# Graph attention on one core: adjacency masks turned in pairs as bytes, one Prelu with the largest score as its last column, and one pass for the low halves

## Chip, cores and metric

One core of one Trainium2 chip runs the kernel. The time is the device time of the execution, in microseconds (us); lower is better. TensorE multiplies matrices, VectorE (DVE), ScalarE (ACT) and GpSimd (POOL) work on tiles of 128 partitions, and SyncE (SP) and GpSimd issue DMAs.

## The reference

There are 8 graphs of 2048 nodes with 256 features; an entry of the adjacency is 1 with probability 0.00195.

```python
h = jnp.maximum(_layernorm(x, axis=-1), 0.0)
Wh = jnp.einsum('bnf,fo->bno', h, W)
f1 = Wh @ a1
f2 = Wh @ a2
e = f1[:, :, None] + f2[:, None, :]
e = jnp.where(e >= 0, e, ALPHA * e)            # ALPHA = 0.2
attention = jnp.where(adj > 0, e, -9e15)
attention = jax.nn.softmax(attention, axis=1)  # over i, for each column j
h_prime = jnp.einsum('bij,bjo->bio', attention, Wh)
return x + jax.nn.elu(h_prime)
```

## The kernel before

**Tiling.** A batch has 16 chunks of 128 columns j of its attention matrix, 128 chunks in all. A chunk is held turned, with its 128 columns j on the partitions and the 2048 rows i along them, so that the softmax over i is one pass along a partition. One chunk goes through this line, with `prob` (two buffers, chunk c in buffer c mod 2) as its place:

1. `load_raw` (GpSimd queue) loads the adjacency of two chunks, 2048 x 256 integers, and the DMA turns them into bf16. `make_mask` (VectorE, L684) makes -2^56 where there is no edge, else 0, in `neg`. `transpose_mask` (TensorE, L387) turns it by 16 transposes into the PSUM tile `tp`.
2. `mask_scores` (VectorE, L696) adds the row of f1 (`f1_row`, the same on all partitions) to the turned mask, writes `prob`, and gives the largest value of each partition in `top`.
3. `attention` (ScalarE): a Prelu of the largest value (L519, bias f2) into `most`, the Prelu of the 2048 scores (L521), the negation of `most` into `shift` (L523), and the Exp with bias `shift` and the sum as accumulator (L530). Prelu rises with its argument, so the Prelu of the largest is the largest Prelu.
4. GpSimd's `split_high` makes the reciprocal of the sum (`small_total` L802, `inv` L805) and the f16 high half of the first 1024 rows (L808, `direct`). ScalarE's `split_high_stored` makes that of the other 1024 (L536, `stored`). VectorE's `split_low` makes what the rounding left, in two passes (L710 for `direct`, L715 for `stored`).
5. TensorE multiplies. `direct_blocks` (L453, L455, L460) takes the first 1024 rows of each chunk into eight accumulators of PSUM over a batch. `store_block` (L435 to L437) takes one block of 128 of the other rows at a time, over 8 stored chunks. High times high, high times low and low times high are three matmuls.

**Ahead of it**, 17 chunks early, x is normalised, turned, and multiplied by W. The statistics are L661 and L666 on VectorE; for four chunks at a time `add_eps` (VectorE, L672) adds epsilon to the variance, `root` (GpSimd, L815) takes the power -1/2, and `make_offset` (VectorE, L677) makes the offset. ScalarE takes f1, f2 (L508) and the f16 high part of the value (L512), and VectorE the remainder (`split_v_low`, L702). f1 goes through DRAM to come back as a row. **Behind it**, sums of halves (L558 ScalarE, L726 VectorE), ELU (L575, L579 ScalarE, L731 VectorE), the sum with x by an accumulating DMA of GpSimd's queue (L828) and the store (L347, SP).

**What sets the order.** Every engine has a loop over steps s, written out by hand, and the engines meet by semaphores alone; an engine runs its instructions in order. For step s (chunk s) the order is:

- VectorE: scores of chunk s (L696), statistics (L661, L666, in every fourth step L672), v remainder (L702), small f1 transpose in every fourth step, low passes of chunk s - 1 (L710, L715), offset in every fourth step (L677), mask of chunk s + 2 (L684), ELU (L731), sum of halves (L726).
- ScalarE: f (L508), v (L512), `attention` of chunk s, the turned x (L542), in half of the steps a kept half (L558), in eight of sixteen an ELU's two passes (L575, L579) around the normalised x (L548), last L536.
- GpSimd: `split_high` of chunk s - 1, the sum's DMA, in every second step `load_raw`, in every fourth step `root`.
- TensorE: x times W, a stored block, the mask of chunk s + 1, a turned x, the direct blocks of chunk s - 1.

The steps with an ELU on ScalarE are, within a batch of 16, those at 2, 3, 5, 7, 9, 11, 13 and 15, and VectorE's part of it follows one step later.

Of the kernel before, what the change touches and what calls it, by code (L numbers as in the profile page):

```python
# [11 lines left out]
BF16 = mybir.dt.bfloat16  # L12

# [3 lines left out]
NOT_AN_EDGE = 2.0 ** 56  # L17
# [4 lines left out]
def graph_attention(nc, x, adj, W, a, out):  # L22

# [26 lines left out]
    with ExitStack() as ctx:  # L50
# [34 lines left out]
        spare = stored[:, 1].rearrange("p g h c -> p (g h c)").bitcast(F32).rearrange("p (i c) -> p i c", c=F)  # L85
# [10 lines left out]
        top = sb("top", [P, R], F32)  # L96
        most = sb("most", [P, R], F32)
# [12 lines left out]
        raw_in = [sem(f"raw_in{i}") for i in range(2)]  # L110
# [27 lines left out]
        most_s = sem("most_s")  # L138
# [7 lines left out]
        lo_direct = sem("lo_direct")  # L146
        lo_stored = sem("lo_stored")
# [150 lines left out]

        block = ctx.enter_context(nc.Block())

        @block.sync
        def _(sp):
            def load_x(c):
                if c - RX >= EARLY:
                    sp.wait_ge(xn_ready, c - RX + 1)
# [50 lines left out]
        def _(pe):  # L356
# [508 lines left out]
```

## Time and profile before

| | before |
|---|---|
| median of 3 runs | 1006.8 us (1006.44 to 1007.97) |
| the profiled execution | 1006.23 us, span from first to last instruction 1004.4 us |
| TensorE busy (matmul) | 958.5 us, 95% of the span |
| TensorE weight loads | 835.2 us, 83% |
| ScalarE busy | 929.5 us, 93% |
| VectorE busy | 875.3 us, 87% |
| GpSimd busy | 544.0 us, 54% |
| DMA queue of GpSimd / of SP | 60.4% / 19.6% of 16 engines |
| granted TensorE clock | 0.997 of full speed |

Busy time is the time in which an engine has an instruction under way. Consecutive instructions of an engine overlap by some 0.1 us in the trace, so distances between starts say more than durations. TensorE's matmul ends are modelled, and its busy share is no proof that it sets the pace. Engine names in rows: PE, ACT, DVE, POOL, SP; L12 is line 12 of the kernel.

### The profile page before, as it was taken

What the parts mean: (1) busy time and instruction counts of PE and PEld (TensorE: products, weight loads), DVE (VectorE), ACT (ScalarE), POOL (GpSimd) and SP (SyncE); (2) the same over time, 40 slices, a digit from 0 to 9 for tenths busy, and PEclk for the clock granted to TensorE, in tenths of its full rate; (3) what the DMA queues carried; (4) which work ended last, traced back from release to release, by engine and by line L of the source; (5) the groups of instructions that cost most, each with busy time, mean ns of one, the idle gap of its engine ahead of it and who ended that gap; (6) DMA issues with size and microseconds to landing.
All of it is one profiled execution on the core that took longest, in us unless ns stands there. A gap on an engine that the chain in (4) does not pass through costs nothing. (4 is left out here: it accounts for less than half of the span.)

```text
span 1004.4 us, 23981 instructions
## 1 busy us (share of the span) xinstructions
PE 958.5 (95%) x8988; PEld 835.2 (83%) x8988; DVE 875.3 (87%) x1261; ACT 929.5 (93%) x1472; POOL 544.0 (54%) x574
## 2 busy tenths in 40 slices
PE   8878999999999999999999999999999999999996
PEld 6656888898888888888888888888888888888886
DVE  7799988999899998899988998899988988798763
ACT  3799999999999999999999999999999999998983
POOL 5445543655545655655556565465565554555534
PEclk9999999999999999999999999999999999999999
DMA  9577657889969978888978987888996987889535
GB/s 222 89 100 116 99 100 119 153 152 161 165 115 164 166 141 157 134 160 158 168 132 137 168 156 148 140 152 152 160 168 114 163 148 125 160 116 147 96 73 168
DMA packets 199061, 142.13 MB, mean 142 GB/s; under 512 B 7329, under 2 KB 187809, under 8 KB 198946
## 3 DMA queue, kind: packets, MB, share of 16 engines
q0 software_dynamic: 140160, 81.80, 60.4%
q1 hardware_dynamic: 58786, 58.81, 19.6%
q8 instruction: 72, 1.18, 0.5%
q14 instruction: 43, 0.35, 0.1%
HBM read 176.16 MB, written 16.84 MB: 192 GB/s over the span
## 5 line engine op out<-in xcount | busy, mean ns | idle before, releaser
L696 DVE CUSTOM_DVE_ANT_0 prob<-tp,f_row 128x2048 f32<-128x2048 bf16 x128 | 292.1, 2282 | 10.5 <-DMA f_row<-f_scratch 10.5
L435 PE MATMUL acc_st<-v,stored 128*128 128x256 f16 x992 | 270.2, 272 | 9.2 <-ACT part L558 5.1
L437 PE MATMUL acc_st<-v,stored 128*128 128x256 f16 x992 | 270.3, 273 | 0.0
L436 PE MATMUL acc_st<-v,stored 128*128 128x256 f16 x992 | 270.3, 272 | 0.0
L530 ACT ACTIVATE prob<-prob,shift 128x2048 f32<-128x2048 f32 x128 | 256.5, 2004 | 9.9
L521 ACT ACTIVATE prob<-prob,f 128x2048 f32<-128x2048 f32 x128 | 255.6, 1997 | 0.0
L808 POOL TENSOR_TENSOR direct<-prob,inv 128x1024 f16<-128x1024 f32 x128 | 242.4, 1894 | 10.0
L802 POOL TENSOR_SCALAR small_total<-total 128x1 f32<-128x1 f32 x128 | 28.7, 224 | 401.9 <-ACT prob L530 401.9
L453 PE MATMUL acc<-v,direct 128*128 128x256 f16 x1024 | 231.4, 273 | 4.8 <-ACT z_direct L564 4.8
L455 PE MATMUL acc<-v,direct 128*128 128x256 f16 x1024 | 231.3, 273 | 0.0
L710 DVE SCALAR_TENSOR_TENSOR direct<-prob,inv,direct 128x1024 f16<-128x1024 f32 x128 | 163.1, 1274 | 23.3 <-POOL direct L808 22.3
L715 DVE SCALAR_TENSOR_TENSOR stored<-prob,inv,stored 128x1024 f16<-128x1024 f32 x128 | 163.6, 1278 | 0.0
L536 ACT ACTIVATE stored<-prob,inv 128x1024 f16<-128x1024 f32 x128 | 146.2, 1142 | 17.0 <-POOL inv L805 17.0
L387 PE MATMUL tp<-ident_b,neg 128*128 128x128 bf16 x2048 | 136.1, 220 | 1.9 <-DVE top L696 1.1
L365 PE MATMUL pre<-w_cat,h_t 128*128 128x258 f32 x444 | 120.9, 394 | 14.7 <-ACT h_t L542 14.6
L460 PE MATMUL acc<-v,direct 128*128 128x256 f16 x1024 | 132.7, 273 | 0.0
L387 PEld LDWEIGHTS tp<-ident_b,neg 128*128 128x128 bf16 x2048 | 125.3, 98 | 7.8 <-issue 5.1
L435 PEld LDWEIGHTS acc_st<-v,stored 128*128 128x128 f16 x992 | 96.8, 98 | 27.6 <-issue 14.9
L436 PEld LDWEIGHTS acc_st<-v,stored 128*128 128x128 f16 x992 | 96.9, 98 | 21.5
L453 PEld LDWEIGHTS acc<-v,direct 128*128 128x128 f16 x1024 | 100.3, 98 | 16.9 <-ACT z_direct L564 6.7
L455 PEld LDWEIGHTS acc<-v,direct 128*128 128x128 f16 x1024 | 100.3, 98 | 11.5
L460 PEld LDWEIGHTS acc<-v,direct 128*128 128x128 f16 x1024 | 100.2, 98 | 11.6
(85 smaller groups left out, 1344.6 us busy)
## 6 DMA issues: line engine op xcount, KB each, us to landing
raw<-in_adj POOLq DMA_DIRECT2D x64, 1024.0 KB, 10.0
y<-in_x SPq DMA_DIRECT2D x64, 256.0 KB, 2.9
out<-y SPq DMA_DIRECT2D x64, 256.0 KB, 2.2
y<-elu POOLq DMA_DIRECT2D x56, 256.0 KB, 4.3
x_in<-in_x SPq DMA_DIRECT2D x108, 128.0 KB, 3.7
f_row<-f_scratch SPq DMA_DIRECT2D x31, 256.0 KB, 6.4
stored<-in_x SPq DMA_DIRECT2D x4, 512.0 KB, 5.9
f_scratch<-f_t SPq DMA_DIRECT2D x124, 0.5 KB
```

The lines of the kernel that those rows point to most:

```text
L387: last = nc.tensor.transpose(tp_b[:, m * P:(m + 1) * P], neg[:, c % 2, m, :], ident_b[:])
L435: nc.tensor.matmul(bank[:, 0:FO], p_st[:, 0, rows], v_c[:, 0, :], start=(c == 0), stop=False)
L436: nc.tensor.matmul(bank[:, 0:FO], p_st[:, 0, rows], v_c[:, 1, :], start=False, stop=False)
L437: last = nc.tensor.matmul(bank[:, 0:FO], p_st[:, 1, rows], v_c[:, 0, :], start=False, stop=(c == G - 1))
L453: nc.tensor.matmul(acc[:, m, :], p_d[:, 0, rows], v_c[:, 0, :], start=(j == 0 and m % 2 == 0), stop=False, skip_group_check=True)
L455: nc.tensor.matmul(acc[:, m, :], p_d[:, 0, rows], v_c[:, 1, :], start=False, stop=False, skip_group_check=True)
L460: last = nc.tensor.matmul(acc[:, m, :], p_d[:, 1, rows], v_c[:, 0, :], start=False, stop=(j == C - 1), skip_group_check=True)
L521: nc.scalar.activation(p, p, ACT.Prelu, bias=f2, alpha=ALPHA).then_inc(leaky, 1)
L530: nc.scalar.activation(p, p, ACT.Exp, bias=shift[:, c % R:c % R + 1], accum_out=total[:, c % R:c % R + 1]).then_inc(prob_ready, 1)
L696: nc.vector.tensor_tensor_reduce(out=prob[:, c % 2, :], in0=tp_b, in1=f1_row[:, b % 2, :], scale=1.0, scalar=-3.0e38, op0=ALU.add, op1=ALU ...
L715: nc.vector.scalar_tensor_tensor(out=st[:, 1, :], in0=p[:, HALF:N], scalar=k, in1=st[:, 0, :], op0=ALU.mult, op1=ALU.subtract).then_inc(lo ...
L808: nc.gpsimd.tensor_tensor(direct[:, c % 2, 0, :], p[:, 0:HALF], k.to_broadcast([P, HALF]), ALU.mult).then_inc(hi_direct, 1)
```

## The change

- **Masks.** A pair of chunks now has its adjacency in two loads of half the size: the even rows and the odd rows of each 256, for the 256 columns of the pair (`load_raw`, now one load a step). `make_masks` writes a byte for each entry, 192 where there is no edge. Two bytes side by side are one 16-bit number, and `transpose_masks` turns these, 16 transposes for two chunks. The low byte belongs to one chunk and the high byte to the other, so the two chunks of a pair are the even and the odd columns, and the rows of x are loaded in that order (`x_rows`, `rows_of`), by which two rows of x or of the output that lie together in memory go to one partition.
- **Scores.** `mask_scores` reads the bytes with a step of 2, subtracts f1 (scaled by 2^-48 through the weights of a) and multiplies by -2^48. Its largest value goes to an additional column of `prob`.
- **ScalarE.** One Prelu over 2049 columns; the small Prelu and `top`, `most` go. The negation waits for that Prelu.
- **Low halves.** `direct` and `stored` become one tile `split`, with its slots laid out so that one VectorE instruction over 2 x 1024 elements makes both low halves, after both high ones. One semaphore `lo_ready` for both.
- **Epsilon** is added by GpSimd ahead of its root.

```diff
-        raw = sb("raw", [P, 2, C, 2 * P], BF16)
+        raw = sb("raw", [P, 4, G, 2 * P], BF16)
         neg = sb("neg", [P, 2, C, P], BF16)
+        neg_bytes = neg[:].rearrange("p b m j -> p b (m j)").bitcast(U8).rearrange("p b (t q j) -> p b t q j", t=2, q=G)
-        prob = sb("prob", [P, 2, N], F32)
-        direct = sb("direct", [P, 2, 2, HALF], F16)
-        stored = sb("stored", [P, 2, G, 2, HALF], F16)
+        prob = sb("prob", [P, 2, N + 2], F32)
+        split = sb("split", [P, 4 + 4 * G, HALF], F16)
+        tp_bytes = tp[:].rearrange("p h c -> p (h c)").bitcast(U8).rearrange("p (i t) -> p t i", t=2)
+        def masks_at(s):
+            if s < 0:
+                return [s + 5] if s >= -5 and s < -3 else []
+            return [2, 3] if s == 0 else ([s + 3] if s + 3 < CH else [])
 rows_of:
-            return tensor[b, r:r + 2 * P, :].rearrange("(t p) f -> p t f", p=P)
+            return tensor[b, r:r + 2 * P, :].rearrange("(p t) f -> p t f", p=P)
+        def x_rows(c):
+            b, j = divmod(c, C)
+            q, t = divmod(j, 2)
+            return x[b, 2 * P * q:2 * P * (q + 1), :].rearrange("(p t) f -> t p f", t=2)[t]
 TensorE:
-                wait(pe, scores, c)
+                wait(pe, scores, 2 * pair)
                 for m in range(C):
-                    last = nc.tensor.transpose(tp_b[:, m * P:(m + 1) * P], neg[:, c % 2, m, :], ident_b[:])
+                    last = nc.tensor.transpose(tp_b[:, m * P:(m + 1) * P], neg[:, pair % 2, m % 2 * G + m // 2, :],
+                                               ident_b[:])
-                if chunk(s + 1):
-                    transpose_mask(s + 1)
+                if chunk(s + 1) and s % 2 == 1:
+                    transpose_masks((s + 1) // 2)
 ScalarE:
-                nc.scalar.activation(most[:, c % R:c % R + 1], top[:, c % R:c % R + 1], ACT.Prelu, bias=f2, alpha=ALPHA
-                                     ).then_inc(most_s, 1)
-                nc.scalar.activation(p, p, ACT.Prelu, bias=f2, alpha=ALPHA).then_inc(leaky, 1)
-                act.wait_ge(most_s, c + 1)
-                nc.scalar.activation(shift[:, c % R:c % R + 1], most[:, c % R:c % R + 1], ACT.Copy, scale=-1.0
+                nc.scalar.activation(p_top, p_top, ACT.Prelu, bias=f2, alpha=ALPHA).then_inc(leaky, 1)
+                act.wait_ge(leaky, c + 1)
+                nc.scalar.activation(shift[:, c % R:c % R + 1], prob[:, c % 2, N:N + 1], ACT.Copy, scale=-1.0
                                      ).then_inc(shift_s, 1)
-                act.wait_ge(leaky, c + 1)
                 act.wait_ge(shift_s, c + 1)
 VectorE:
-            def add_eps(g):
-                dve.wait_ge(mv_s, 4 * g + 4)
-                nc.vector.tensor_scalar(var_eps[:, rs], mv[:, rs, 1], EPS, None, ALU.add).then_inc(var_s, 1)
-                dve.wait_ge(raw_in[pair % 2], 16 * (pair // 2 + 1))
-                nc.vector.tensor_scalar(neg[:, c % 2], raw[:, pair % 2, :, c % 2 * P:(c % 2 + 1) * P], 0.0, -NOT_AN_EDGE, ALU.is_le, ALU.mult
-                                        ).then_inc(neg_ready, 1)
+            def make_masks(n):
+                pair, t = divmod(n, 2)
+                dve.wait_ge(raw_in[n % 4], 16 * (n // 4 + 1))
+                wait(dve, tp_ready, pair - 1)
+                nc.vector.tensor_scalar(neg_bytes[:, pair % 2, t], raw[:, n % 4], 0.0, NOT_AN_EDGE,
+                                        ALU.is_le, ALU.mult).then_inc(neg_ready, 1)
                 nc.vector.tensor_tensor_reduce(
-                    out=prob[:, c % 2, :], in0=tp_b, in1=f1_row[:, b % 2, :], scale=1.0, scalar=-3.0e38,
-                    op0=ALU.add, op1=ALU.max, accum_out=top[:, c % R:c % R + 1]).then_inc(scores, 1)
+                    out=prob[:, c % 2, 0:N], in0=tp_bytes[:, c % 2, :], in1=f1_row[:, b % 2, :], scale=-1.0 / F1_SCALE,
+                    scalar=-3.0e38, op0=ALU.subtract, op1=ALU.max, accum_out=prob[:, c % 2, N:N + 1]).then_inc(scores, 1)
                 dve.wait_ge(hi_direct, c + 1)
+                dve.wait_ge(hi_stored, c + 1)
                 wait(dve, direct_done, c - 1)
-                nc.vector.scalar_tensor_tensor(out=direct[:, c % 2, 1, :], in0=p[:, 0:HALF], scalar=k,
-                                               in1=direct[:, c % 2, 0, :], op0=ALU.mult, op1=ALU.subtract
-                                               ).then_inc(lo_direct, 1)
-                dve.wait_ge(hi_stored, c + 1)
-                nc.vector.scalar_tensor_tensor(out=st[:, 1, :], in0=p[:, HALF:N], scalar=k, in1=st[:, 0, :],
-                                               op0=ALU.mult, op1=ALU.subtract).then_inc(lo_stored, 1)
+                nc.vector.scalar_tensor_tensor(
+                    out=split[:, lo_d:lo_s + 1:lo_s - lo_d, :], in0=prob[:, c % 2, 0:N].rearrange("p (h c) -> p h c", h=2),
+                    scalar=inv[:, c % R:c % R + 1], in1=split[:, hi_d:hi_s + 1:hi_s - hi_d, :],
+                    op0=ALU.mult, op1=ALU.subtract).then_inc(lo_ready, 1)
 GpSimd:
-                wait(pool, neg_ready, 2 * pair - 2)
-                nc.gpsimd.dma_start(raw[:, pair % 2], adj[b].rearrange("(c p) j -> p c j", p=P)[
-                    :, :, 2 * P * q:2 * P * (q + 1)]).then_inc(raw_in[pair % 2], 16)
+                wait(pool, neg_ready, n - 3)
+                nc.gpsimd.dma_start(raw[:, n % 4], adj[b].rearrange("(q p t) j -> t p q j", p=P, t=2)[
+                    t, :, :, 2 * P * q:2 * P * (q + 1)]).then_inc(raw_in[n % 4], 16)
             def root(g):
+                pool.wait_ge(mv_s, 4 * g + 4)
+                wait(pool, xn_ready, 4 * g + 4 - RS)
+                nc.gpsimd.tensor_scalar(var_eps[:, rs], mv[:, rs, 1], EPS, None, ALU.add).then_inc(var_s, 1)
                 pool.wait_ge(var_s, g + 1)
-                if s % 2 == 0 and s >= 0 and chunk(s + 4):
-                    load_raw(s // 2 + 2)
+                if s >= -1 and chunk(s + 5):
+                    load_raw(s + 5)
-                if s == -16:
-                    load_raw(0)
-                if s == -12:
-                    load_raw(1)
+                if s in (-16, -15, -12, -11):
+                    load_raw((-16, -15, -12, -11).index(s))
```

## Rows read from the trace of the kernel before

**Rows 1.** Groups: line, engine, operation, tiles, shapes, count | busy us, mean ns | idle us, releaser.

```profile
L387 PE MATMUL tp<-ident_b,neg 128*128 128x128 bf16 x2048 | 136.1, 220 | 1.9 <-DVE top L696 1.1
L684 DVE TENSOR_SCALAR neg<-raw 128x2048 bf16<-128x2048 bf16 x128 | 87.8, 686 | 0.0
...
L802 POOL TENSOR_SCALAR small_total<-total 128x1 f32<-128x1 f32 x128 | 28.7, 224 | 401.9 <-ACT prob L530 401.9
```

**Rows 2.** Waits of ScalarE: us in total, times, longest us.

```profile
ACT f L508 <- PE pre L365: 1.9, 6, 0.4
```

**Rows 3.** Timeline, ScalarE, one batch, the big Prelus: start us, duration us, instruction.

```profile
506.37 2.01 ACT L521 ACTIVATE prob<-prob,f 128x2048 f32<-128x2048 f32 x1
...
514.21 2.01 ACT L521 ACTIVATE prob<-prob,f 128x2048 f32<-128x2048 f32 x1
...
536.87 1.99 ACT L521 ACTIVATE prob<-prob,f 128x2048 f32<-128x2048 f32 x1
...
544.79 1.99 ACT L521 ACTIVATE prob<-prob,f 128x2048 f32<-128x2048 f32 x1
...
552.29 2.00 ACT L521 ACTIVATE prob<-prob,f 128x2048 f32<-128x2048 f32 x1
...
559.18 1.99 ACT L521 ACTIVATE prob<-prob,f 128x2048 f32<-128x2048 f32 x1
...
566.68 1.99 ACT L521 ACTIVATE prob<-prob,f 128x2048 f32<-128x2048 f32 x1
...
573.54 1.99 ACT L521 ACTIVATE prob<-prob,f 128x2048 f32<-128x2048 f32 x1
...
581.40 2.01 ACT L521 ACTIVATE prob<-prob,f 128x2048 f32<-128x2048 f32 x1
...
588.24 2.00 ACT L521 ACTIVATE prob<-prob,f 128x2048 f32<-128x2048 f32 x1
...
625.52 2.01 ACT L521 ACTIVATE prob<-prob,f 128x2048 f32<-128x2048 f32 x1
```

**Rows 4.** Timeline of ScalarE, 554 to 559 us.

```profile
554.18 0.19 ACT L523 ACTIVATE shift<-most 128x1 f32<-128x1 f32 x1
554.46 2.01 ACT L530 ACTIVATE prob<-prob,shift 128x2048 f32<-128x2048 f32 x1
...
558.98 0.29 ACT L519 ACTIVATE most<-top,f 128x1 f32<-128x1 f32 x1
```

**Rows 5.** Timelines of GpSimd and VectorE around two roots.

```profile
149.26 1.03 POOL L815 TENSOR_TENSOR rstd<-var_eps,minus_half 128x4 f32<-128x4 f32 x1
...
538.40 2.13 POOL L815 TENSOR_TENSOR rstd<-var_eps,minus_half 128x4 f32<-128x4 f32 x1
...
538.35 1.28 DVE L715 SCALAR_TENSOR_TENSOR stored<-prob,inv,stored 128x1024 f16<-128x1024 f32 x1
540.56 0.16 DVE L677 SCALAR_TENSOR_TENSOR offset<-mv,rstd 128x4 f32<-128x4 f32 x1 [0.94 <-POOL rstd L815]
```

**Rows 6.** Timelines of GpSimd and VectorE, 566 to 572 us (step 8).

```profile
566.33 1.27 POOL L794 DMA_DIRECT2D raw<-in_adj  x1
567.62 1.53 POOL L815 TENSOR_TENSOR rstd<-var_eps,minus_half 128x4 f32<-128x4 f32 x1
...
566.62 0.42 DVE L702 TENSOR_TENSOR v<-pre,v 128x256 f16<-128x256 f32 x1 [0.21 <-ACT v L512]
566.96 1.28 DVE L710 SCALAR_TENSOR_TENSOR direct<-prob,inv,direct 128x1024 f16<-128x1024 f32 x1
568.15 1.28 DVE L715 SCALAR_TENSOR_TENSOR stored<-prob,inv,stored 128x1024 f16<-128x1024 f32 x1
...
569.42 0.68 DVE L684 TENSOR_SCALAR neg<-raw 128x2048 bf16<-128x2048 bf16 x1
...
571.02 2.28 DVE L696 CUSTOM_DVE_ANT_0 prob<-tp,f_row 128x2048 f32<-128x2048 bf16 x1
```

**Rows 7.** The page's DMA issues: KB each, median us from issue to landing.

```profile
out<-y SPq DMA_DIRECT2D x64, 256.0 KB, 2.2
```

More of the change, by code:

```diff
@@ L16 @@
 EPS = 1e-5
-NOT_AN_EDGE = 2.0 ** 56
+F1_SCALE = 2.0 ** -48
+NOT_AN_EDGE = 192.0
 P_BITS = 14
@@ L107, in graph_attention @@
         tp_b = tp[:].rearrange("p h c -> p (h c)").bitcast(BF16)
+        tp_bytes = tp[:].rearrange("p h c -> p (h c)").bitcast(U8).rearrange("p (i t) -> p t i", t=2)
         acc_banks = acc[:].rearrange("p (h m) o -> p h (m o)", m=2)
-        raw_in = [sem(f"raw_in{i}") for i in range(2)]
+        raw_in = [sem(f"raw_in{i}") for i in range(4)]
         x_in_s = [sem(f"x_in_s{i}") for i in range(RX)]
@@ L181, in f2_col, with direct_slot, stored_slot @@
             return 64 + c % RF
+        def direct_slot(c, low):
+            return (10, 0)[c % 2] + low
+        def stored_slot(c, low):
+            return ((12, 2), (28, 20))[c // G % 2][c % 2] + 2 * (c % G // 2) + low
         def x_buf(c):
@@ L416, in store_block @@
                 group, q = divmod(n, G)
-                pe.wait_ge(lo_stored, G * (group + 1))
+                pe.wait_ge(lo_ready, G * (group + 1))
                 if n > LAST - G:
@@ L431, in store_block @@
                 for c in range(G):
-                    p_st = stored[:, group % 2, c]
+                    p_hi = split[:, stored_slot(G * group + c, 0), :]
+                    p_lo = split[:, stored_slot(G * group + c, 1), :]
                     v_c = v[:, (G * group + c) % RV]
                     rows = slice(q * P, (q + 1) * P)
-                    nc.tensor.matmul(bank[:, 0:FO], p_st[:, 0, rows], v_c[:, 0, :], start=(c == 0), stop=False)
-                    nc.tensor.matmul(bank[:, 0:FO], p_st[:, 0, rows], v_c[:, 1, :], start=False, stop=False)
-                    last = nc.tensor.matmul(bank[:, 0:FO], p_st[:, 1, rows], v_c[:, 0, :], start=False,
+                    nc.tensor.matmul(bank[:, 0:FO], p_hi[:, rows], v_c[:, 0, :], start=(c == 0), stop=False)
+                    nc.tensor.matmul(bank[:, 0:FO], p_hi[:, rows], v_c[:, 1, :], start=False, stop=False)
+                    last = nc.tensor.matmul(bank[:, 0:FO], p_lo[:, rows], v_c[:, 0, :], start=False,
                                             stop=(c == G - 1))
@@ L446, in direct_blocks @@
                     pe.wait_ge(f_ready, LEAD)
-                p_d = direct[:, c % 2]
+                p_hi, p_lo = split[:, direct_slot(c, 0), :], split[:, direct_slot(c, 1), :]
                 v_c = v[:, c % RV]
@@ L763, in _ @@
                     multiply_w(3)
-                if s == -5:
-                    make_mask(0)
-                if s == -4:
-                    make_mask(1)
-                if chunk(s + 2) and s >= 0:
-                    make_mask(s + 2)
+                for n in masks_at(s):
+                    make_masks(n)
                 for k in finish(s - 1):
@@ L803, in split_high @@
                 pool.wait_ge(total_s, c + 1)
-                wait(pool, lo_stored, c - R + 1)
+                wait(pool, lo_ready, c - R + 1)
                 nc.gpsimd.tensor_tensor(k, t, minus_one[:], ALU.pow).then_inc(inv_ready, 1)
```

66 lines of the change are left out of this document (27 added, 39 removed).

## The prediction

> **What bounds the kernel now.** I read the groups of instructions first. TensorE looks like the bound by its busy share, and the change takes half of its mask transposes away: 136.1 us busy for 2048 of them, 66 ns each, so at most 68 us for 1024 [rows 1]. Then I read who waited for whom. In the steady loop ScalarE waited for TensorE's projection 6 times and 1.9 us in all [rows 2]. TensorE is full, but the engine that needs it hardly waits for it, so what it saves should mostly turn into idle time.
>
> The pace shows in the starts of the big Prelu, one for each chunk (a "step"). A batch of 16 steps lasts 625.52 - 506.37 = 119.15 us; I number its steps 0 to 15 from 506.37. Their lengths are, for step 0, 7.84; step 4, 7.92; step 5, 7.50; step 6, 6.89; step 7, 7.50; step 8, 6.86; step 9, 7.86; step 10, 6.84; and step 12, which has the same ScalarE work as step 10, I take at 6.84 too [rows 3]. By the kernel's table of finish steps, 5, 7 and 9 hold ScalarE's two ELU passes, 4, 6, 8 and 10 don't. So ScalarE gives 6.84 for its plain work, 7.50 with the ELU and 7.86 with the ELU and a kept half, back to back. Only step 4 stands out: without ELU it should take 6.84 and takes 7.92. Without that 1.1 us a batch would be ScalarE's own 118.0.
>
> Step 4 shows who comes second. GpSimd's root takes 2.13 us there, VectorE's offset sits idle 0.94 us for it [rows 5], and behind the offset in VectorE's queue stand the mask, the ELU, the sum of halves and the next masked scores. In step 8 VectorE's chain, from the v remainder at 566.62 over both low passes, offset and mask to the next scores at 571.02 and their end 2.28 later [rows 6], is done at 573.30; the next Prelu is at 573.54 with 0.20 of a small Prelu ahead of it [rows 3]. VectorE has no slack in such steps.
>
> **ScalarE.** The one-element Prelu goes. In the step shown it starts at 558.98 and the big one at 559.18: 0.20 us less [rows 3, 4]. The negation now waits for the big Prelu. Today it starts at 554.18, under the tail of the Prelu that runs from 552.29 to 554.29, ends at 554.37, and Exp starts 0.09 later [rows 3, 4]. With the same 0.09 for a wait it will start at 554.38, end at 554.57 and let Exp go at 554.66: Prelu to Exp 2.37 us for 2.17, +0.20. All of ScalarE's work is queued behind this wait. Sum per step: nothing, with ends at -0.05 and +0.05 (6 us over 128 steps). The extra column is one element in 2049.
>
> **The mask.** It now writes bytes. Before: 0.686 us for 2048 elements, 16 bits in and out [rows 1]. The slow end is the other pass of 2048 elements, 2.28 us [rows 6], about 1 ns an element over a fixed 0.15; the fast end is 0.686. No row has a one-source pass with a one-byte output. I take the middle in ratio, half the fast speed: (0.686 - 0.15) x 2 + 0.15 = 1.22 us, +0.53, because one stream has lost the width that both have today while the pass keeps its single source.
> The Trainium skill, "DVE: opcode table, instruction layouts, handler registers and perf-mode slots", section 7 (Perf-mode slots), says that the fourfold mode needs a 2-byte source and destination, and that a one-source op with a stream of another width still has the twofold one. By that page and the clock in "VectorE: DVE Perf Modes" the estimate would be 1.22 us as well; no run shows it yet.
>
> **The low halves in one pass.** Today 1.28 each; the second starts 1.19 after the first, and the mask 1.27 after the second with the small offset between [rows 6]. One pass of 2048 elements lies between 2.28 and 2.56; taken 2.34, or 2.26 to the start of the next instruction: 0.13 less. It waits for both high halves, but ScalarE's is done long before GpSimd's. TensorE gets the direct low half 1 us later; it isn't the last one.
>
> **Epsilon moves to GpSimd: the largest term.** A small op costs GpSimd 0.22 us [rows 1], 0.31 with its semaphore. What matters is when it can start. The root takes 1.03 us when it begins clear of the low passes [rows 5]. In step 8 it begins at 567.62, inside the pass that runs 566.96 to 568.24, and takes 1.53. In step 4 it begins at 538.40, 0.05 after the second pass has started, and takes 2.13, 1.1 more [rows 5, 6]. So an op of GpSimd that comes while VectorE runs a low pass is held to the end of that pass; today it gets in between the two, with one pass of 2.34 it can't.
> Where will GpSimd stand? Its mask load starts 0.35 before the Prelu (566.33, 566.68) and takes 1.27 [rows 3, 6]. With Exp 0.2 later it starts 0.15 before. Half a load costs 0.64 to 1.27; taken 1.1, near the row, as issuing rarely scales with the bytes. Epsilon is then due at Prelu + 0.95 in step 8 and not earlier in step 4 (a sum's DMA is ahead of it), and at + 0.6 in steps 0 and 12, which follow a step longer by 0.36. The low pass starts at Prelu + 0.49 (566.96 - 566.68 = 0.28, plus the 0.20 that the Prelu is earlier) [rows 3, 6]. So epsilon is held to Prelu + 2.75, takes 0.31, the root 1.03, and the offset starts at Prelu + 4.1. VectorE stands idle for 1.3 us.
>
> **The root steps.** From there: offset 0.07, mask 1.14 (1.22 less the overlap), ELU and sum 1.00 (569.42 to 571.02 is 1.60, of which the mask 0.60), scores 2.28, and 0.04 to the Prelu [rows 6]. Steps 4 and 8: 4.1 + 0.07 + 1.14 + 1.00 + 2.32 = 8.63. Steps 0 and 12 have no sum (0.40): 8.23. Against 7.92, 6.86, 7.84 and 6.84: +0.71, +1.77, +0.39, +1.39, together +4.3.
>
> **The other steps.** Without a root VectorE's chain is 0.49 + 2.26 + 1.14 + 2.32 = 6.21 plus ELU 0.60, sum 0.40, and 0.13 taken for the small f1 transpose of every fourth step. Step 6 has all three: 7.34 against 6.89, +0.45. Steps 10 and 14 lack the sum: 6.94, +0.1 each. The others stay ScalarE's. A batch: +4.9.
>
> **The rest.** Six batches with ELU work: 29.4, less 1.4 because the last of them has no root in its step 12. The first batch has three such steps without ELU or sum, 7.63 against 6.84: +2.4, and its steps that wait for TensorE give back 1.5 (cap 1.9, rows 2). The last 16 chunks have no x work; GpSimd's high half, low pass, mask and scores form a ring over two steps there, +0.39 for each two, at most 8 x 0.39 = 3.1, taken 2.2. The start: two masks are 0.53 longer, one passed on, +0.4. 64 more load issues on GpSimd: nothing, as it waits 401.9 us for Exp [rows 1]. Residual and output in 2 KB pieces: a store lands in 2.2 us [rows 7], and the end after the last block hangs on five or so; -1.2 (ends 0 and -3). Sum: 29.4 - 1.4 + 2.4 - 1.5 + 2.2 + 0.4 - 1.2 = +30.3.
>
> The profiled execution took 1006.23 us around its span of 1004.4; 1006.2 + 30.3 = 1036.5. The median of the timed runs is 0.6 above it, within their spread, and I predict 1036.5.
>
> **Rivals.**
> Not slower: the mask stays near 0.69 us and GpSimd reaches the root before Prelu + 0.49, which needs a half load of 0.6 us or less. Then ScalarE's floor holds, 118.0 a batch: -1.1 x 6 - 1.5 - 1.2, 997 us. For it: VectorE hardly delays anyone today. Against it: the held roots of rows 5. If TensorE were the bound after all, 1006 - 68 = 938; rows 2 speak against it. Together 9%, of which 2% within 0.2% (2 us, about what a measurement can tell).
> Half of it: mask fast but root held (steps 4 and 8 8.10, step 12 7.70, +2.2 a batch), or mask at half speed and root in time (+1.8 a batch): both about 1017. 18%.
> Mask at one element at a time, 2.28 us: VectorE is last in nearly every step, some +15 us a batch, 1120. 5%.
> The forecast case spans 1023 (load 0.64: steps 0 and 12 escape, 10 us; less the end's gain) to 1043 (ScalarE's term +6). 68%.
> The range holds the forecast case and the 1017 cases: 1011 to 1045. Faster 0.07, same 0.02, slower 0.91.
>
> **What would show it.** Right: the mask's group near 1.22 us, the low pass near 2.34; GpSimd's epsilon group at 1.5 to 2 us (it is the one held) and the root back near 1.0; VectorE's offset idle about 1.3 us for the root, 28 times; Prelu to Exp 2.37; batches of 124 us, steps 4 and 8 the longest at 8.6; TensorE's share down without a gain. Wrong: an offset that doesn't wait, a mask group at 0.7 or 2.3, or a negation that starts much later than 0.09 after the Prelu's end.

## The result, and the profile after

The changed kernel takes 1034.5 us (median of 4 runs, 1033.7 to 1035.2) where the kernel before takes 1006.6 beside it: ratio 1.0274, interval 1.0256 to 1.0292. The prediction was 1036.5 in a range of 1011 to 1045. The profiled execution spans 1033.4 us, 29.0 more than the 1004.4 of before.

The page's head, busy us by engine (share, instructions):

```profile
span 1033.4 us, 21637 instructions
...
PE 925.6 (90%) x7964; PEld 771.3 (75%) x7964; DVE 911.1 (88%) x1101; ACT 924.8 (89%) x1344; POOL 652.7 (63%) x670
```

TensorE does less and is idle more. VectorE and GpSimd are busier; part of GpSimd's extra time is instructions that stand still while they count as busy, as the groups show (line, engine, operation, tiles, shapes, count | busy us, mean ns | idle us, releaser):

```profile
L724 DVE SCALAR_TENSOR_TENSOR split<-prob,inv,split 128x2048 f16<-128x2048 f32 x128 | 299.6, 2340 | 20.0 <-POOL split L814 19.5
...
L698 DVE TENSOR_SCALAR neg<-raw 128x2048 uint8<-128x2048 bf16 x128 | 156.2, 1221 | 0.0
...
L408 PE MATMUL tp<-ident_b,neg 128*128 128x128 bf16 x1024 | 68.4, 220 | 3.3 <-DVE prob L709 3.2
...
L808 POOL TENSOR_SCALAR small_total<-total 128x1 f32<-128x1 f32 x128 | 52.2, 408 | 322.9 <-ACT prob L550 322.9
...
L821 POOL TENSOR_SCALAR var_eps<-mv 128x4 f32<-128x4 f32 x32 | 50.4, 1574 | 9.1 <-DVE mv L686 8.5
L823 POOL TENSOR_TENSOR rstd<-var_eps,minus_half 128x4 f32<-128x4 f32 x32 | 35.6, 1113 | 2.7
```

The mask, 0.686 us before [rows 1], takes 1.221; the low pass 2.340; the 1024 transposes are half as many at 67 ns each, where it was 66. Epsilon on GpSimd, four elements in each partition, takes 1.57 us in the mean. The scale of the sum, 224 ns before [rows 1], takes 408: an instruction that did not change got longer. Who waited (us in total, times, longest us):

```profile
PE pre L386 <- ACT h_t L562: 43.8, 73, 3.0
ACT split L556 <- POOL inv L811: 42.5, 54, 1.5
...
DVE offset L691 <- POOL rstd L823: 34.2, 28, 1.3
...
ACT prob L542 <- DVE prob L709: 16.4, 32, 0.7
```

VectorE waits 28 times for the root, up to 1.3 us. ScalarE, which sets the pace in most steps, waits 42.5 us for 1/sum and 16.4 for masked scores. TensorE's projection waits for ScalarE, so what TensorE saved is idle time. One step 4 shows how these hang together (start us, duration us, instruction): GpSimd, then VectorE, then ScalarE.

```profile
552.15 0.95 POOL L836 DMA_DIRECT2D y<-elu  x1
552.82 1.25 POOL L800 DMA_DIRECT2D raw<-in_adj  x1
553.77 1.48 POOL L821 TENSOR_SCALAR var_eps<-mv 128x4 f32<-128x4 f32 x1
555.33 1.06 POOL L823 TENSOR_TENSOR rstd<-var_eps,minus_half 128x4 f32<-128x4 f32 x1
556.76 1.06 POOL L808 TENSOR_SCALAR small_total<-total 128x1 f32<-128x1 f32 x1 [0.37 <-ACT prob L550]
557.91 0.84 POOL L811 TENSOR_TENSOR inv<-small_total,minus_one 128x1 f32<-128x1 f32 x1
...
552.82 2.34 DVE L724 SCALAR_TENSOR_TENSOR split<-prob,inv,split 128x2048 f16<-128x2048 f32 x1
556.42 0.16 DVE L691 SCALAR_TENSOR_TENSOR offset<-mv,rstd 128x4 f32<-128x4 f32 x1 [1.26 <-POOL rstd L823]
556.50 1.23 DVE L698 TENSOR_SCALAR neg<-raw 128x2048 uint8<-128x2048 bf16 x1
557.65 0.68 DVE L742 SCALAR_TENSOR_TENSOR elu<-elu,z_st 128x512 f32<-128x512 f32 x1
558.25 0.48 DVE L737 SCALAR_TENSOR_TENSOR z_st<-acc_st,tops,part 128x256 f32<-128x256 f32 x1
558.64 2.28 DVE L709 CUSTOM_DVE_ANT_0 prob<-tp,f_row 128x2048 f32<-128x2048 uint8 x1
...
552.30 2.01 ACT L542 ACTIVATE prob<-prob,f 128x2049 f32<-128x2049 f32 x1
554.35 0.20 ACT L544 ACTIVATE shift<-prob 128x1 f32<-128x1 f32 x1
554.58 2.00 ACT L550 ACTIVATE prob<-prob,shift 128x2048 f32<-128x2048 f32 x1
...
558.79 1.15 ACT L556 ACTIVATE split<-prob,inv 128x1024 f16<-128x1024 f32 x1 [1.35 <-POOL inv L811]
...
560.97 2.00 ACT L542 ACTIVATE prob<-prob,f 128x2049 f32<-128x2049 f32 x1 [0.71 <-DVE prob L709]
```

Epsilon comes at 553.77, inside the low pass that runs 552.82 to 555.16, and ends at 555.25. The root follows, the offset starts 4.12 us after the Prelu (4.1 was forecast), and mask, ELU, sum of halves and scores stand behind it. The step takes 560.97 - 552.30 = 8.67 us. A second hold was not forecast: the scale of the sum comes at 556.76, inside the mask (556.50 to 557.73), and takes 1.06. In this step that costs nothing: ScalarE waits 1.35 for 1/sum, but 0.71 more for the scores, which come last.

### The profile page after: what moved, and what is told of

It is laid out like the page before. It is cut to its first block, busy times and chain, and to the rows that moved or that the text cites. A ratio compares the mean times of both kernels' runs of the same rounds, so it can differ in the third digit from the quotient of the medians.

```text
span 1033.4 us, 21637 instructions
## 1 busy us (share of the span) xinstructions
PE 925.6 (90%) x7964; PEld 771.3 (75%) x7964; DVE 911.1 (88%) x1101; ACT 924.8 (89%) x1344; POOL 652.7 (63%) x670
## 4 chain that ended last, share of the span: by engine, by line
POOL 52%; issue 35%; PE 5%; DMA 3%; ACT 3%; POOLq 1%; DVE 1%; SPq 0%; ACTq 0%; DVEq 0%
POOL split L814 17%; POOL raw L800 10%; POOL inv L811 7%; POOL y L836 5%; POOL small_total L808 5%; POOL var_eps L821 5%; POOL rstd L823 3%; ACT prob L542 2%; DMA out<-y 1%; PE pre L386 1%; DMA y<-in_x 1%; PE tp L408 1%; PE acc L483 1%; PE acc L476 1%; PE acc_st L458 1%
## 5 line engine op out<-in xcount | busy, mean ns | idle before, releaser
L724 DVE SCALAR_TENSOR_TENSOR split<-prob,inv,split 128x2048 f16<-128x2048 f32 x128 | 299.6, 2340 | 20.0 <-POOL split L814 19.5
L709 DVE CUSTOM_DVE_ANT_0 prob<-tp,f_row 128x2048 f32<-128x2048 uint8 x128 | 292.0, 2281 | 1.9 <-DMA f_row<-f_scratch 1.8
L458 PE MATMUL acc_st<-v,split 128*128 128x256 f16 x992 | 270.2, 272 | 20.9 <-DVE z_st L737 13.5
L542 ACT ACTIVATE prob<-prob,f 128x2049 f32<-128x2049 f32 x128 | 257.3, 2010 | 16.4 <-DVE prob L709 16.4
L460 PE MATMUL acc_st<-v,split 128*128 128x256 f16 x992 | 270.4, 273 | 0.0
L459 PE MATMUL acc_st<-v,split 128*128 128x256 f16 x992 | 270.3, 272 | 0.0
L814 POOL TENSOR_TENSOR split<-prob,inv 128x1024 f16<-128x1024 f32 x128 | 242.5, 1895 | 10.0
L476 PE MATMUL acc<-v,split 128*128 128x256 f16 x1024 | 232.5, 274 | 10.6 <-ACT z_direct L584 9.4
L478 PE MATMUL acc<-v,split 128*128 128x256 f16 x1024 | 232.4, 274 | 0.0
L556 ACT ACTIVATE split<-prob,inv 128x1024 f16<-128x1024 f32 x128 | 146.4, 1144 | 42.5 <-POOL inv L811 42.5
L698 DVE TENSOR_SCALAR neg<-raw 128x2048 uint8<-128x2048 bf16 x128 | 156.2, 1221 | 0.0
L483 PE MATMUL acc<-v,split 128*128 128x256 f16 x1024 | 133.5, 273 | 6.8 <-DVE split L724 6.1
L458 PEld LDWEIGHTS acc_st<-v,split 128*128 128x128 f16 x992 | 96.7, 97 | 42.2 <-issue 29.6
L483 PEld LDWEIGHTS acc<-v,split 128*128 128x128 f16 x1024 | 95.3, 98 | 32.0 <-DVE split L724 21.5
L476 PEld LDWEIGHTS acc<-v,split 128*128 128x128 f16 x1024 | 100.5, 98 | 23.9 <-ACT z_direct L584 11.4
L459 PEld LDWEIGHTS acc_st<-v,split 128*128 128x128 f16 x992 | 96.8, 98 | 20.9
L478 PEld LDWEIGHTS acc<-v,split 128*128 128x128 f16 x1024 | 100.6, 98 | 11.8
```

Source lines behind the costliest of these rows:

```text
L458: nc.tensor.matmul(bank[:, 0:FO], p_hi[:, rows], v_c[:, 0, :], start=(c == 0), stop=False)
L459: nc.tensor.matmul(bank[:, 0:FO], p_hi[:, rows], v_c[:, 1, :], start=False, stop=False)
L460: last = nc.tensor.matmul(bank[:, 0:FO], p_lo[:, rows], v_c[:, 0, :], start=False, stop=(c == G - 1))
L476: nc.tensor.matmul(acc[:, m, :], p_hi[:, rows], v_c[:, 0, :], start=(j == 0 and m % 2 == 0), stop=False, skip_group_check=True)
L478: nc.tensor.matmul(acc[:, m, :], p_hi[:, rows], v_c[:, 1, :], start=False, stop=False, skip_group_check=True)
L483: last = nc.tensor.matmul(acc[:, m, :], p_lo[:, rows], v_c[:, 0, :], start=False, stop=(j == C - 1), skip_group_check=True)
```

## The experiments

All were timed against the kernel before on the same chip, whose medians lay at 1006.4 to 1006.8.

| kernel | edit | us | ratio (interval) |
|---|---|---|---|
| changed kernel | | 1034.5 | 1.0274 (1.0256-1.0292) |
| e1_eps_vector | epsilon back on VectorE | 1027.6 | 1.0213 (1.0196-1.0230) |
| e2_two_low | low halves in two passes | 1036.0 | 1.0295 (1.0279-1.0310) |
| e5_eps_two | both of these | 1011.5 | 1.0048 (1.0033-1.0063) |
| e4_small_prelu | the one-element Prelu back | 1040.7 | 1.0342 (1.0326-1.0357) |
| e6_turn_twice | every mask transpose twice | 1037.6 | 1.0309 (1.0293-1.0324) |
| e3_root_first | epsilon and root ahead of sum's transfer and load | 1021.1 | 1.0158 (1.0123-1.0192) |
| e9_offset_later | VectorE's offset a step later | 1024.0 | 1.0175 (1.0158-1.0192) |
| e10_both_later | root and offset a step later | 1012.2 | 1.0055 (1.0040-1.0070) |
| e12_before_later | the kernel before, same shift | 999.9 | 0.9944 (0.9922-0.9965) |
| e13_mask16_alone | shorter mask | 1005.0 | 0.9985 (0.9975-0.9994) |
| e8_mask16 | e9 and the shorter mask | 993.2 | 0.9872 (0.9857-0.9886) |
| e11_later_mask16 | e10 and the shorter mask | 996.8 | 0.9910 (0.9884-0.9936) |

**Undoing the two edits that the held epsilon needs.** Theory: epsilon is held because it comes during one long low pass; rival: the loss is the mask or something else.

```diff
-  nc.gpsimd.tensor_scalar(var_eps[:, rs], mv[:, rs, 1], EPS, None, ALU.add)   # in root(g)
+  nc.vector.tensor_scalar(var_eps[:, rs], mv[:, rs, 1], EPS, None, ALU.add)   # behind aggregate(c), c % 4 == 3
```

> The changed kernel with epsilon added by VectorE again, behind its statistics; the single low pass and everything else stay. Theory (held op): a GpSimd op that falls due while VectorE runs a low pass is held to the end of that pass. The root itself is then held to the end of the 2.34 us pass in place of epsilon, and the offset comes only 0.3 us earlier: 28 x 0.3 = 8 us less, about 1026 us, VectorE's offset still idle about 0.9 us each time. Rival (epsilon's place is the cause): epsilon on GpSimd is what makes the root late, and with it back on VectorE most of the 28 us go, about 1008 us.

Measured 1027.6, near the theory's number: the epsilon's own 0.31 us goes, but the root is then held in its place.

```diff
-  scalar_tensor_tensor(out=split[:, lo_d:lo_s + 1:lo_s - lo_d, :], ... prob[:, c % 2, 0:N] ...)
+  scalar_tensor_tensor(out=split[:, lo_d, :], ... prob[:, c % 2, 0:HALF] ...)
+  scalar_tensor_tensor(out=split[:, lo_s, :], ... prob[:, c % 2, HALF:N] ...)
```

> The changed kernel with the low halves in two passes of 1024 elements again, epsilon still on GpSimd. Theory (held op): epsilon gets in between the two passes, but the root 0.3 us behind it falls into the second pass and is held to its end, so the offset comes at most 0.2 us earlier, and each step in which VectorE is last costs 0.13 us more: 1030 to 1037 us. Rival (the single pass is the cause by itself): most of the 28 us go, about 1008 us.

Measured 1036.0, within the theory's range: with two passes, two held instructions need two places to get in. Of the 26 groups whose epsilon fell into the first pass, 20 went as expected, epsilon to the end of the first pass and the root to the end of the second. In step 4 of six batches epsilon stood through both passes, though it had come 0.9 us into the first one, as in the first batch, where it got in between. Why is not shown. One of each kind:

```profile
67.17 0.45 POOL L825 TENSOR_SCALAR var_eps<-mv 128x4 f32<-128x4 f32 x1
...
181.62 1.64 POOL L825 TENSOR_SCALAR var_eps<-mv 128x4 f32<-128x4 f32 x1
```

> The changed kernel with both undone: epsilon on VectorE and two low passes of 1024; the paired masks, their longer pass and the half loads stay. Theory (held op): the root falls due in the first low pass, is held to its end and finished before the second one ends, the offset waits no more: 1007 to 1011 us, far more than the sum of the two single undoings (7 us less, and 1.5 more). Rival (two independent costs): the sum of the single undoings, 1029 us.

Measured 1011.5. Alone the two give 7.0 and -1.5 us, together 23.1: they are not additive. With two passes, one instruction of GpSimd gets in where the first ends and the second starts (all 26 roots that met a low pass ended 0.87 to 0.91 us behind the end of the first); with two instructions, or with a single pass, the offset is late.

**ScalarE and TensorE.**

```diff
-  activation(p_top, p_top, ACT.Prelu, bias=f2, alpha=ALPHA)            # 2049 columns
+  activation(most, prob[:, c % 2, N:N + 1], ACT.Prelu, bias=f2, alpha=ALPHA)
+  activation(p, p, ACT.Prelu, bias=f2, alpha=ALPHA)
```

> The changed kernel with the one-element Prelu ahead of the big one again, reading the additional column, and the negation waiting for it alone; the big Prelu over 2048 columns. By the trace after the change the negation starts 0.03 us behind the Prelu's end and Exp 0.03 behind the negation, Prelu to Exp 2.28 us where 2.37 was forecast. Theory: the single Prelu is then worth 0.09 us a step, and taking it back costs 128 x 0.09 = 11 us: 1045 us. Rival (the forecast's own term): worth nothing, 1034.5 us within 2.

Measured 1040.7, between the two, so neither number was right: the single Prelu is worth 6.2 us.

```diff
-  for m in range(C):
+  for m in 2 * list(range(C)):
       last = nc.tensor.transpose(tp_b[:, m * P:(m + 1) * P], neg[:, pair % 2, ...
```

> The changed kernel with each pair's 16 transposes done twice into the same place, so that TensorE has all 2048 mask transposes of the kernel before, 56 to 68 us of its time more. Theory (TensorE is last nowhere that counts): 1034 to 1037 us, the extra work goes into its idle time. Rival (the change gained on TensorE what it lost elsewhere): 10 us more or worse, 1045 us up.

1024 transposes more, back at the number of before:

```profile
L408 PE MATMUL tp<-ident_b,neg 128*128 128x128 bf16 x2048 | 126.4, 220 | 3.3 <-DVE prob L709 3.2
```

Measured 1037.6: 58.0 us more busy and 3.0 us more time, 2.5 of which lie in the first batch (from its first Prelu to the next batch's 114.1 us for 111.6). Halving the transposes gained next to nothing elsewhere, for TensorE waits for ScalarE anyway.

**Where epsilon and root stand in GpSimd's queue.** Here the root goes right behind the high half, ahead of the sum's transfer and the mask's load.

```diff
   if chunk(s - 1):
       split_high(s - 1)
+  if s >= 0 and root_at(s) is not None:
+      root(root_at(s))
```

> The changed kernel with one thing moved: in the steady loop GpSimd does epsilon and the root ahead of the sum's DMA and the mask load. Theory (held op): GpSimd reaches both before VectorE's low pass starts, nothing is held, the offset waits no more: 28 times 1.2 us less, about 1001 us, below the kernel before; root steps 4 and 8 near 7.3 us. Rival (VectorE is simply full: the longer mask and its passes carry the loss): at most 10 us less, 1025 us or more.

Measured 1021.1 (four executions between 1018.9 and 1027.5): between theory and rival, so neither number was right. GpSimd now waits for statistics of the same step, and epsilon and root race with the low pass. Two of its roots, each above the low pass beside it:

```profile
213.20 1.04 POOL L823 TENSOR_TENSOR rstd<-var_eps,minus_half 128x4 f32<-128x4 f32 x1
...
213.31 2.34 DVE L724 SCALAR_TENSOR_TENSOR split<-prob,inv,split 128x2048 f16<-128x2048 f32 x1
```

```profile
333.82 3.06 POOL L823 TENSOR_TENSOR rstd<-var_eps,minus_half 128x4 f32<-128x4 f32 x1
...
333.63 2.34 DVE L724 SCALAR_TENSOR_TENSOR split<-prob,inv,split 128x2048 f16<-128x2048 f32 x1
```

Started 0.11 us ahead of the low pass the root takes 1.04; started 0.19 behind, 3.06. Both are step 8 of their batch: 7.27 us long in the first case, 8.57 in the second.

**Taking VectorE's wait away, not GpSimd's hold.**

```diff
-  if offset_at(s) is not None: make_offset(offset_at(s))            # behind the low pass
+  if s > 0 and offset_at(s - 1) is not None: make_offset(offset_at(s - 1))   # a step later, behind the scores
```

> The changed kernel with one thing moved: in the steady loop VectorE makes the offset one step later, behind the next scores, where the root has long been done; GpSimd's order and its held epsilon stay as they are. Theory (the loss is VectorE's idle time in front of the offset): the 28 waits of 1.2 us go; steps 4 and 8 fall from 8.65 to 7.3, step 12 from 8.23 to 6.9, step 0 from 8.8 to 7.8, a batch from 123.8 to 118.7, together 33 us less: 1001 us, 0.5% below the kernel before. Rival (something else in those steps, GpSimd's held ops, sets their length): at most 10 us less.

Measured 1024.0, the rival's number. VectorE's waits for the root shrink from 34.2 to 1.1 us, and only 10.5 us of time go. GpSimd and VectorE in a step 8, and ScalarE's wait:

```profile
577.79 3.13 POOL L823 TENSOR_SCALAR var_eps<-mv 128x4 f32<-128x4 f32 x1
581.00 1.40 POOL L825 TENSOR_TENSOR rstd<-var_eps,minus_half 128x4 f32<-128x4 f32 x1
582.49 0.23 POOL L810 TENSOR_SCALAR small_total<-total 128x1 f32<-128x1 f32 x1
...
577.41 2.34 DVE L724 SCALAR_TENSOR_TENSOR split<-prob,inv,split 128x2048 f16<-128x2048 f32 x1
579.67 1.22 DVE L698 TENSOR_SCALAR neg<-raw 128x2048 uint8<-128x2048 bf16 x1
580.80 0.69 DVE L742 SCALAR_TENSOR_TENSOR elu<-elu,z_st 128x512 f32<-128x512 f32 x1
```

```profile
ACT split L556 <- POOL inv L813: 44.0, 53, 1.5
```

VectorE no longer pauses behind the low pass, so epsilon is held through the low pass and the mask behind it (to 580.92), the root is held by the ELU's pass as well (1.40 us), and 1/sum is late for ScalarE. It was late before this edit too, 42.5 us in all, but masked scores then came later still in steps 4, 8 and 12; now ScalarE waits 6.1 us for those, not 16.4, and 1/sum is what sets these steps. The loss has moved from one wait to another.

**Both a step later.** Epsilon and root of a group, a step old, go first behind the high half; the offset follows in that step.

```diff
+  if s > 0 and root_at(s - 1) is not None: root(root_at(s - 1))              # GpSimd, behind split_high(s - 1)
+  if s > 0 and offset_at(s - 1) is not None: make_offset(offset_at(s - 1))   # VectorE, behind the low pass
```

> The changed kernel, with epsilon and root of a group (GpSimd) one step later and first behind the high half, ahead of the sum's transfer and the mask's load, and with VectorE's offset of that group in the same later step, behind the low pass. The statistics are then some 5 us old when GpSimd comes to epsilon, so both small operations should start before the low pass does (the run with the root first had them beside its start, and where the root began 0.11 us ahead of the pass it took 1.04 us, where 0.19 behind it 3.06). Theory (the whole loss of the root steps is that GpSimd's small operations are held by VectorE's long passes, whoever then waits for them): neither VectorE at the offset nor ScalarE at the scale 1/sum waits, and the steps 4, 8 and 12 of a batch fall from 8.67, 8.62 and 8.23 to about 7.4, 7.4 and 7.3, step 0 from 8.81 to about 7.9: 4.3 us for each batch, some 30 in all, and 3 in the first batch: 1000 to 1006. Rival (the root steps are long for another reason as well: with either place of the root tried so far, some engine still waited): 1016 or more.

Measured 1012.2, 22.3 us less than the changed kernel and 6 above the theory's range. Steps 4, 8 and 12 fall from 8.68, 8.62 and 7.99 to 7.26, 7.20 and 6.81 (means over batches 1 to 6, of which the last has no root in its step 12) and step 0 from 8.76 to 7.76, each somewhat more than expected. The missing part lies in the steps where the root is still too late, three in the first batch (8.06 us instead of 6.75), step 13 of batches 1 to 5 (8.79 instead of 7.77) and one in batch 6: 3 x 1.31 + 5 x 1.02 + 0.5 = 9.5 us; less these, the time would be 1002.7. One root in time and one late, each above its low pass, and what the late one does to the load, to 1/sum and to ScalarE:

```profile
546.51 1.04 POOL L825 TENSOR_TENSOR rstd<-var_eps,minus_half 128x4 f32<-128x4 f32 x1
...
546.87 2.34 DVE L724 SCALAR_TENSOR_TENSOR split<-prob,inv,split 128x2048 f16<-128x2048 f32 x1
```

```profile
72.76 3.00 POOL L825 TENSOR_TENSOR rstd<-var_eps,minus_half 128x4 f32<-128x4 f32 x1
75.73 1.87 POOL L802 DMA_DIRECT2D raw<-in_adj  x1
...
72.51 2.35 DVE L724 SCALAR_TENSOR_TENSOR split<-prob,inv,split 128x2048 f16<-128x2048 f32 x1
...
78.59 1.15 ACT L556 ACTIVATE split<-prob,inv 128x1024 f16<-128x1024 f32 x1 [1.57 <-POOL inv L813]
```

Over the 27 roots of the loop in this kernel: the 17 that started 0.32 to 0.62 us ahead of the low pass took 1.04 to 1.05, the 5 that started 0.06 behind it 3.18 to 3.19, the 4 that started 0.20 to 0.26 behind it 3.00 to 3.04. No duration lies between. One more, in step 1, started 0.02 behind the pass and took 1.04: at a near tie either side can win (in e1, of ten roots that started within 0.01 us of the pass, eight took 3.22 and two 1.06).

> The kernel before with the same shift: the root of a group (GpSimd) one step later and first behind the high half, the offset in that later step behind the low half. Epsilon is VectorE's here, and there are two low passes. Theory: the kernel before also loses something where its root took 2.13 us instead of 1.03 and VectorE was idle 0.94 us ahead of the offset, in some of the root steps (at step 8, with none at step 4): 28 x 0.2 to 0.3: 998 to 1003. Rival: the wait was covered, 1005 to 1008. Beside the changed kernel with the same shift it tells whether the rest of the change (single low pass, single Prelu, paired transposes, longer mask) gains or costs.

Measured 999.9: the kernel before has the same disease in a mild form. Its held root of 2.13 us [rows 5] now takes 1.01,

```profile
540.51 1.01 POOL L817 TENSOR_TENSOR rstd<-var_eps,minus_half 128x4 f32<-128x4 f32 x1
```

step 4 falls from 7.92 to 6.82 and a batch from 119.0 to 117.8. With the same placing, the rest of the change still costs 12.3 us (1012.2 against 999.9), so its other parts do not pay either; 9.5 of the 12.3 are the nine late roots above, where the kernel before with the same shift has none (all 27 of its loop's roots take 1.01 to 1.02).

**The mask's length.** The same bytes, made two at a time as 16-bit numbers, from an adjacency that lies in bytes.

```diff
-  raw = sb("raw", [P, 4, G, 2 * P], BF16)
+  raw = sb("raw", [P, 4, G, 2 * P], U8)
-  tensor_scalar(neg_bytes[...], raw[...], 0.0, NOT_AN_EDGE, ALU.is_le, ALU.mult)
+  tensor_scalar(neg_pairs[...], raw_pairs[...], -NOT_AN_EDGE, 257 * NOT_AN_EDGE, ALU.mult, ALU.add)   # uint16 views
```

> The changed kernel with nothing moved, and only the mask shorter: the 16-bit operation, from an adjacency that the load turns into bytes (this takes the adjacency as only 0 and 1). Theory (the held epsilon costs about 1.0 us for each root step as a cost of its own, and the mask's extra 0.53 us adds to it where VectorE is late): steps 4, 8 and 12 go to 8.1, 8.1 and 7.7, step 0, where the mask held 1/sum, to 8.3, the twelve others as in the run with the offset later and this mask (7.39 in the mean): a batch of 120.8 where it was 123.8: 1010 to 1016. Rival 1 (mask and epsilon are separate, additive losses): 31 us less, as it was beside the offset's shift: about 1004. Rival 2 (with the epsilon held, the mask's length is hidden behind the waiting): 1025 or more.

Measured 1005.0, the number of the first rival, and my theory's 1010 was too high. Groups, and then waits:

```profile
L700 DVE TENSOR_SCALAR neg<-raw 128x1024 uint16<-128x1024 uint16 x128 | 54.1, 423 | 0.0
...
L810 POOL TENSOR_SCALAR small_total<-total 128x1 f32<-128x1 f32 x128 | 30.3, 237 | 316.0 <-ACT prob L552 316.0
```

```profile
DVE offset L693 <- POOL rstd L825: 34.1, 28, 1.3
...
ACT split L558 <- POOL inv L813: 20.4, 50, 1.0
```

The offset waits exactly as long as before the edit, yet 29.5 us are gone. My theory went wrong by counting 0.53 us for the mask, its growth over the kernel before, where this edit takes 0.80 off it (1.221 to 0.423). The root steps fell by just that: in the batches where all have a root, 8.69 to 7.83, 8.62 to 7.83, 8.23 to 7.45, and my chain of VectorE gives 8.63 - 0.80 = 7.83 and 8.23 - 0.80 = 7.43. In step 0 and in the first batch's root steps (7.77 to 6.97), where ScalarE is last, the same 0.8 comes by another way: the mask hardly holds the scale of the sum any more (1.01 to 0.24 in a step 0, 408 to 237 ns in the mean). So the mask's length is paid on whichever engine is last. As this mask is also shorter than the 0.686 of the kernel before, the change's own part in the 29.5 is an estimate, 0.53 / 0.80 of it, some 20 us; a byte mask of 0.69 us was not run.

> As the run with the offset one step later, and the adjacency loaded as bytes by the DMA and the mask made of two bytes at a time as one 16-bit number n, 192 x 257 - 192 n (this takes the adjacency as 0 or 1, as the inputs have it, where the other kernels take any value over 0). 1024 elements of 2 bytes in and out in place of 2048. Theory: the pass is in the fast mode of the kernel before, 0.15 + 0.536 / 2 = 0.42 us; VectorE is then last nowhere in the steady loop, a batch is ScalarE's 116.6, the ring over two steps in the last chunks is 0.8 shorter: 982 to 988 us. Rival (the mask's length costs nothing once the offset doesn't wait): as the run with the offset one step later, within 3 us.

> As the run with both one step later, and the mask made with the 16-bit operation from an adjacency that the load turns into bytes (this takes the adjacency as only 0 and 1, where the kernel takes any value). Theory: the run with the offset alone later and this mask gave 993.2, with root steps of 7.04 us; these fall to about 6.75 and step 0 from 8.04 to about 7.7: 983 to 989. Rival: with the mask short the root steps were already free of GpSimd, and nothing more is gained: 992 to 995.

With the offset later and the short mask, e8, 993.2: the fastest of all, 1.3% under the kernel before, but 5 us above what I expected: its root steps still take 7.03 and 7.04 us where steps without a root take 6.75, and ScalarE still waits 20.9 us for 1/sum. With root and offset later and the short mask, e11, 996.8: both its forecasts failed. VectorE reaches the low pass sooner there, so the root starts 0.25 us behind it in 20 of 27 cases and takes 3.0 us. A shorter mask made the root lose the race that it had won.

## Why the prediction was right, point by point

| part | forecast | measured |
|---|---|---|
| to the first Prelu | +0.4 | +1.6 |
| first batch | +0.9 | -0.4 |
| six batches | +28.0 | +26.0 |
| last 15 steps | +2.2 | +1.6 |
| from the last Prelu | -1.2 | +0.2 |
| sum | +30.3 | +29.0 |

The mechanism was right, and most of the sum with it. That the sum is only 1.3 off is in part luck: the five parts were off by +1.2, -1.3, -2.0, -0.6 and +1.4.

**TensorE's saving is worthless.** Right outside the first batch: e6 prices 1024 transposes at 3.0 us, busy 58.

**The mask at half speed, 1.22 us.** Measured 1.221. What the Trainium skill gave for it, in "DVE: opcode table, instruction layouts, handler registers and perf-mode slots", section 7 (Perf-mode slots), twofold speed for a one-source op whose source and destination are not both 2 bytes wide, is borne out.

**Low halves in one pass, 2.34 us.** Measured 2.340.

**Epsilon held to the end of the low pass, offset at Prelu + 4.1, VectorE idle for 1.3 us.** Right in place, size and number (4.12; 1.3 at the longest; 28 times). That the hold is the low pass's doing is shown by e3 and e10, where the same root in the same kernel takes 1.04 or 3.0 us by its start alone, and that both the move to GpSimd and the single pass are needed for the loss by e1, e2 and e5. The Trainium skill, "SBUF — State Buffer", section "SBUF: two separate sides", has a rule for it: VectorE with two SBUF inputs and GpSimd share a pair of ports, the one that starts first keeps it for its whole instruction and the other blocks. For GpSimd the rows above agree; whether it gets in between two passes in a row, the rule doesn't say. For VectorE they don't agree: the 17 low passes of e10 that began while a root ran took 2.343 us in the mean, as did the other 111.

Steps 0 and 12 were a near thing. Epsilon was forecast 0.11 us behind the start of the low pass and came 0.01 to 0.02 behind it. Once, at 769.11, it came 0.12 ahead and took 0.28; the root behind it was then held in its place, 3.02 us, and VectorE waited 0.95 us for 1.25. So an epsilon that only just escapes saves 0.3 us, not the whole wait.

**Root steps.** Steps 4 and 8 were forecast at 8.63 and took 8.67 and 8.62, step 12 at 8.23 and took 8.23 where it has a root. Step 0 was forecast at 8.23 and took 8.81 in batches 3 and 4: I followed VectorE's chain only. The mask holds the scale of the sum, 1/sum comes late, and ScalarE is last there. The prediction had counted the mask's length for VectorE and not for GpSimd.

**ScalarE, nothing per step.** Mis-sized, and outside its own ends of 0.05 either way. Exp starts 2.28 us after the Prelu, not 2.37: the negation starts 0.03 behind the big Prelu and Exp 0.03 behind the negation, not the 0.09 taken. That 0.09 was read where Exp has one semaphore more to wait for; with that wait back, in e4, it is 0.08 again. Steps with the ELU take 7.41 for 7.50, and e4 gives 6.2 us for all.

**Six batches.** 2 us too much: step 0 gave +0.6 a batch, ScalarE's 0.09 in some ten steps took 0.9 back.

**The first batch.** The three root steps took 7.77 each, for 7.63, and 6.82, 6.82 and 7.23 before: +2.4, as forecast. What the steps that waited for TensorE give back was mis-sized: the five others from step 10 on took 7.10 to 7.74 us before and take 6.75, 2.8 in all for 1.5. Some 0.4 of it is ScalarE's gain of above; the rest still exceeds the cap that I took, the 1.9 us of rows 2, and e6, whose TensorE has the old number of transposes, loses 2.5 again.

**The start.** Mis-sized, +1.6 for +0.4, and its cause stays open. Two masks do run beside a pair of GpSimd's normalising passes, which takes 2.96 us, but in e13, with the short mask, the pair takes 1.19 and the first Prelu comes at 38.09 us all the same, for 38.11. In both, and in the kernel before, VectorE's first scores wait for the transfer of the f1 row (the kernel before, the changed one, e13):

```profile
33.99 2.29 DVE L696 CUSTOM_DVE_ANT_0 prob<-tp,f_row 128x2048 f32<-128x2048 bf16 x1 [1.58 <-DMA f_row<-f_scratch]
...
35.78 2.29 DVE L709 CUSTOM_DVE_ANT_0 prob<-tp,f_row 128x2048 f32<-128x2048 uint8 x1 [1.76 <-DMA f_row<-f_scratch]
...
35.75 2.29 DVE L711 CUSTOM_DVE_ANT_0 prob<-tp,f_row 128x2048 f32<-128x2048 uint8 x1 [2.47 <-DMA f_row<-f_scratch]
```

**The end.** I expected 1.2 us from 2 KB pieces. Nothing came, and the stores take longer to land than the 2.2 us of before [rows 7]:

```profile
out<-y SPq DMA_DIRECT2D x64, 256.0 KB, 5.3
```

Why they do was not tried; in e13, whose masks are loaded as half the bytes, the median is 5.4.

**Rivals.** "Not slower" needed GpSimd to reach the root before the low pass. e10 built that and got 1012, not 997, as the longer mask and nine late roots remain. "Half of it" named 1017 both for a fast mask with the root held, which is nearly e13 and took 1005, and for a root in time with the slow mask, which is nearly e10 and took 1012. The first was priced at a mask of 0.69 us: its steps of 8.10, 8.10 and 7.70 less the further 0.27 are the 7.83, 7.83 and 7.45 of e13. It counted nothing for ScalarE's 0.09 a step and for shorter last chunks.

## What to carry to other kernels

A small GpSimd operation is priced by when it starts, not by its size: look for the long VectorE passes that it can fall into, and place it where its inputs are old and the pass hasn't begun. Merging two VectorE passes removes the place between them at which GpSimd got in, so a merge and a move to GpSimd have to be judged together. After taking a wait away, look at what the same hold does to the next engine, and again after every change of a length: a race that is won by 0.3 us can be lost by a faster neighbour.

## What the runs showed of the hardware that I had not expected

- The one-source mask in its 1.22 us form holds GpSimd too (the scale of the sum, 224 to 408 ns in the mean, 1.06 us in the row shown); the 16-bit form, 0.42 us for the same bytes, left it at 237.
- A held GpSimd instruction isn't always let in where one VectorE pass follows another without a wait. Between two low passes the root got in each time in e5 (26 of 26), epsilon in e2 20 times of 26; between the low pass and the mask epsilon did not in e9: the one at 577.79 stood through both, as did the 24 others that came during a low pass.
- The masked scores (2.28 us, one source in PSUM and one in SBUF) hold nothing: the 56 scales of the sum that fell within such a pass after the change took 0.22 to 0.25 us.
- GpSimd's issue of a load is held as well: 1.87 us for the one at 75.73 in e10, beside the mask, and for two more, against 0.92 to 1.26 elsewhere in e10.
- A ScalarE instruction that waits for the one ahead of it on the same engine starts 0.03 to 0.04 us after its end in the changed kernel; an Exp that waits for one semaphore more starts 0.08 after the negation's end (the kernel before, e4).
